# Reordering the opening of a fused transformer block: last context rows, query projection and folds

## The edit

The spreading of the last context rows is cut from four batches to two: batches 0 and 1 are loaded side by side into row 0 of a cleared 128x512 tile, and one product with a tile of ones spreads them; batches 2 and 3 are loaded by two broadcast DMAs. The warming products start as soon as the identity is built. Each query sum gets a PSUM bank to itself, and the query weights stay one load. The bias load moves to ScalarE's queue, and the loads of key weights and context change places. All four folds run before the first scores, the small bias products go between the first scores, and VectorE and ScalarE follow that order. On VectorE the first maxima of the second batch come before the low parts of the first batch's probabilities; the copy qb goes away.

```diff
@@ -54,15 +54,13 @@
 PIECES = 3
 BKD = 130
 
-SCORES_IN = ((0, 0), (0, 1), (1, 0), (0, 2), (0, 3), (1, 1), (1, 2), (1, 3))
-
 
 HIGH_AT = ((), ((0, 0),), ((0, 1), (0, 2)), ((1, 0), (1, 1)))
 HIGH_AFTER = {1: ((5, 1), (5, 2)), 2: ((6, 0), (6, 1)), 3: ((6, 2), (7, 0)), 4: ((7, 1), (7, 2)),
               5: ((8, 0), (8, 1)), 6: ((8, 2), (9, 0)), 7: ((9, 1), (9, 2))}
 
 
-WARM = {"start": 4, "norm": 8, "features": 7, "mask": 1, "halves": 1, "divide": 3, "copy": 2, "center": 4}
+WARM = {"start": 4, "spread": 1, "norm": 8, "features": 7, "mask": 1, "halves": 1, "divide": 3, "copy": 2, "center": 4}
 
 QX_BY = {"vector": ((0, 4), (4, 8)), "scalar": ((7, 8), (2, 4)), "pool": ((4, 7), (0, 2))}
 
@@ -148,13 +146,12 @@
         of_head = sb("of_head", [P, LH // KC])
         zero = sb("zero", [P, 1])
         eps_sb = sb("eps_sb", [P, 1])
-        sel4 = sb("sel4", [NB, NB, P])
+        ones = sb("ones", [P, P])
         bq_sb = sb("bq_sb", [P, HP])
         bk_sb = sb("bk_sb", [P, HP])
         bkd = sb("bkd", [P, 2 * BKD])
         bv_sb = sb("bv_sb", [P, HP])
         bo_row = sb("bo_row", [1, D])
-        last_rows = sb("last_rows", [NB, D])
         gate = sb("gate", [P, KC, E])
         gate_h = sb("gate_h", [P, KC, E], F32R)
         gate_l = sb("gate_l", [P, KC, E], F32R)
...
@@ -246,10 +243,10 @@
         fw_h = [at(slot_at[s] + FW * 4, f"fw_h{s}", [P, FW], F32R) for s in range(SLOTS)]
 
         ps = ctx.enter_context(nc.psum_tensor("ps", [P, 8, 512], F32))
-        LAST_BANK = (4, 5)
-        Q_BANK = (1, 2)
+        LAST_BANK = 1
+        Q_BANK = (4, 0)
         FOLD_BANK = (((4, 5), (6, 7)), ((1, 2), (3, 0)))
-        QB_BANK = 0
+        QB_BANK = 7
         S_BANK = 4
         PT_BANK, U_BANK = (1, 2), (3, 0)
         ATT_BANK = ((4, 5), (6, 7))
...
@@ -357,28 +356,23 @@
         def made_fold(g, dt, odd):
             return ps[:, FOLD_BANK[g][dt][odd], :].rearrange("p (h b q) -> p h b q", h=4, q=T)
 
-        def made(b, t):
-
-            return SCORES_IN.index((b, t)) + 1 if b < 2 else QT * b + t + 1
-
         def biases(b, t):
 
-            return t + 1 if b == 0 else QT + 2 * (b - 1) + t // 2 + 1
+            return max(t, 1) if b == 0 else QT + 2 * (b - 1) + t // 2
 
         block = ctx.enter_context(nc.Block())
 
-        IDENT, SELECT, EPS_READY, PADS, ALL_MASKS = 2, 4, 6, 9, 14
+        IDENT, ONES, EPS_READY, PADS, ALL_MASKS = 2, 3, 5, 8, 13
 
 
         @block.sync
         def _(sp):
             sp.dma_start(x[:], a["x"]).then_inc(ld["x"], 16)
-            sp.dma_start(wq[:], a["wqT"]).then_inc(ld["wq"], 16)
-            sp.dma_start(bq_sb[:], a["bq"]).then_inc(ld["bq"], 16)
-            for i in range(2):
+            sp.dma_start(wq[:], a["wqT"]).then_inc(wq_ld, 16)
+
+            def load_wk(i):
                 w = slice(4 * i, 4 * i + 4)
                 sp.dma_start(wk[:, w], a["wk"][:, w]).then_inc(wk_ld[i], 16)
-            sp.dma_start(bk_sb[:], a["bk"]).then_inc(ld["bk"], 16)
 
             def load_ct(b):
                 sp.dma_start(ct[:, b], a["ctxT"][b]).then_inc(ct_ld[b], 16)
@@ -387,14 +381,22 @@
                 sp.dma_start(cn[:, b], a["ctx"][b, 0:KT * P, :].rearrange("(k p) d -> p k d", p=P)
                              ).then_inc(cn_ld[b], 16)
 
+            def spread_last(b):
+                sp.dma_start(cn_last[:, b], a["ctx"][b, NK - 1].partition_broadcast(P)).then_inc(cn_ld[b], 16)
+
+            load_wk(0)
             load_ct(0)
+            load_wk(1)
+            sp.dma_start(bk_sb[:], a["bk"]).then_inc(ld["bk"], 16)
             load_ct(1)
             load_cn(0)
             load_ct(2)
             load_cn(1)
+            load_ct(3)
             load_cn(2)
-            load_ct(3)
+            spread_last(2)
             load_cn(3)
+            spread_last(3)
             sp.dma_start(fw_raw[0][:], a["ffn"][:, 0:FW]).then_inc(fw_ld[0], 16)
             sp.dma_start(wv[:], a["wvT"]).then_inc(ld["wv"], 16)
             sp.dma_start(bv_sb[:], a["bv"]).then_inc(ld["bv"], 16)
@@ -434,9 +436,7 @@
             st.link(nc.gpsimd.memset(ident[:], 0.0))
             st.link(nc.gpsimd.affine_select(out=ident[:], in_=ident[:], compare_op=ALU.not_equal, fill=1.0,
                                             base=0, pattern=[[-1, P]], channel_multiplier=1))
-            st.link(nc.gpsimd.memset(sel4[:], 0.0))
-            st.link(nc.gpsimd.affine_select(out=sel4[:], in_=sel4[:], compare_op=ALU.not_equal, fill=1.0,
-                                            base=0, pattern=[[-1, NB], [0, P]], channel_multiplier=1))
+            st.link(nc.gpsimd.memset(ones[:], 1.0))
             st.link(nc.gpsimd.memset(zero[:], 0.0))
             st.link(nc.gpsimd.memset(eps_sb[:], LN_EPS))
             st.link(nc.gpsimd.memset(bkd[:], 0.0))
@@ -476,7 +476,7 @@
                 split(ct_h[s][:], ct_l[s][:], ct[:, b], ct_split, 2 * (b - 1))
 
             def split_cn(b):
-                pool.wait_ge(cn_ld[b], 16)
+                pool.wait_ge(cn_ld[b], 16 if b < 2 else 32)
 
                 nc.gpsimd.tensor_tensor(cn[:, b], cn[:, b], cn_last[:, b, None, :].broadcast_to([P, KT, D]),
                                         ALU.subtract).then_inc(cn_split, 1)
@@ -497,12 +497,12 @@
 
             keep_last(0)
             split_ct(1)
-            pool.wait_ge(last_copied, 2)
+            pool.wait_ge(last_copied, 1)
             split_cn(0)
             split_ct(2)
             split_cn(1)
+            split_ct(3)
             split_cn(2)
-            split_ct(3)
             split_cn(3)
             pool.wait_ge(ld["gate"], 16)
             split(gate_h[:], gate_l[:], gate[:], gate_ready, 0)
@@ -537,7 +537,10 @@
                 nc.scalar.activation(lnt[:, n, 0:1], ln_v[:, n:n + 1], ACT.Exp, scale=-0.5).then_inc(ln_y, 1)
 
 
-            act.dma_start(last_rows[:], a["ctx"][:, NK - 1, :]).then_inc(ld["last"], 16)
+            act.wait_ge(pad_clear, 1)
+            act.dma_start(last_pad[0:1, :].rearrange("o (b d) -> o b d", d=D),
+                          a["ctx"][0:2, NK - 1, :].rearrange("(o b) d -> o b d", o=1)).then_inc(ld["last"], 16)
+            act.dma_start(bq_sb[:], a["bq"]).then_inc(ld["bq"], 16)
             nc.scalar.preload_act_table_set("natural_log_exp_and_others")
             act.wait_ge(masks, EPS_READY)
 
@@ -547,11 +550,9 @@
                 copy(xT[:, 0, :], ps[:, ROWS_BANK[n][0], 0:P]).then_inc(xT_ready["scalar"], 1)
 
             guess(0)
+            act.wait_ge(last_made, 1)
+            copy(cn_last[:, 0:2, :], ps[:, LAST_BANK, :].rearrange("p (b d) -> p b d", d=D)).then_inc(last_copied, 1)
             copy_rowsT(0)
-            for i in range(2):
-                act.wait_ge(last_made, i + 1)
-                copy(cn_last[:, 2 * i:2 * i + 2, :], ps[:, LAST_BANK[i], :].rearrange("p (b d) -> p b d", d=D)
-                     ).then_inc(last_copied, 1)
 
             def fold_copies(g, dt):
 
@@ -583,11 +584,8 @@
             fold_copies(0, 0)
             fold_copies(0, 1)
             fold_copies(1, 0)
-            exp(0, 0)
-            exp(0, 1)
             fold_copies(1, 1)
-            exp(0, 2)
-            exp(0, 3)
+            exps(0)
             for b in range(NB):
                 for k in range(KT):
 
@@ -731,6 +729,7 @@
                 dve.wait_ge(xT_made, KC * n + 2)
                 V.tensor_copy(xT[:, 1, :], ps[:, ROWS_BANK[n][1], 0:P]).then_inc(xT_ready["vector"], 1)
 
+            V.memset(last_pad[:], 0.0).then_inc(pad_clear, 1)
             dve.wait_ge(ld["x"], 16)
             layernorm(0, x[:])
             copy_rowsT(0)
@@ -741,7 +740,7 @@
             dve.wait_ge(ld["bq"], 16)
             for i in range(2):
                 dve.wait_ge(q_made, i + 1)
-                V.tensor_tensor(q[:, 4 * i:4 * i + 4, :], bank3(Q_BANK[i], 4),
+                V.tensor_tensor(q[:, 4 * i:4 * i + 4, :], ps[:, Q_BANK[i]:Q_BANK[i] + 4, 0:P],
                                 bq_sb[:, 4 * i:4 * i + 4, None].broadcast_to([P, 4, P]), ALU.add
                                 ).then_inc(q_ready, 1)
 
@@ -753,11 +752,10 @@
             def query_bias():
 
                 dve.wait_ge(qb_made, 2)
-                V.tensor_copy(qb[:], ps[:, QB_BANK, P:P + NB * QT].rearrange("p (b t) -> p b t", t=QT)
-                              ).then_inc(qb_ready, 1)
+                made = ps[:, QB_BANK, P:P + NB * QT].rearrange("p (b t) -> p b t", t=QT)
+                st.link(V.tensor_scalar(qbs[:], made, SCALE, None, ALU.mult))
+                V.scalar_tensor_tensor(qb_left[:], made, -SCALE, qbs[:], ALU.mult, ALU.add).then_inc(qb_ready, 1)
                 dve.wait_ge(qb_ready, 2)
-                st.link(V.tensor_scalar(qbs[:], qb[:], SCALE, None, ALU.mult))
-                st.link(V.scalar_tensor_tensor(qb_left[:], qb[:], -SCALE, qbs[:], ALU.mult, ALU.add))
 
             def maxima(b, i):
 
@@ -765,17 +763,19 @@
                 tt = slice(2 * i, 2 * i + 2)
                 banks = slice(S_BANK + 2 * i, S_BANK + 2 * i + 2)
```

(147 more changed lines are left out.)

## The program it belongs to

```python
# x (32, 32, 256), context (32, 257, 256); 16 heads of 64; all float32
def xattn(queries, keys, values):            # keys = values = context
    q = (queries @ Wq.T + bq).reshape(b, nq, H, D_K).transpose(0, 2, 1, 3)
    k = (keys @ Wk.T + bk).reshape(...).transpose(0, 2, 1, 3)
    v = (values @ Wv.T + bv).reshape(...).transpose(0, 2, 1, 3)
    att = softmax(einsum('bhqd,bhkd->bhqk', q, k) / sqrt(64))
    return einsum('bhqk,bhkd->bhqd', att, v)... @ Wo.T + bo
x = x + xattn(layernorm(x), context, context)
x = x + causal_linear_attention(layernorm(x))     # 16 heads of 16
x = x + moe(layernorm(x))                         # 8 experts, top 2, and a shared one
```

## Baseline

| | |
|---|---|
| median of 3 runs | 117.95 us (117.86 to 126.3) |
| profiled execution: its own time | 117.9 us |
| its span (slowest core, core 2) | 116.2 us; cores 114.5 to 116.2 |
| TensorE products / weight loads busy | 104.9 us (90%) / 92.8 us (80%) |
| VectorE / ScalarE / GpSimd busy | 58.7 (50%) / 62.4 (54%) / 78.3 us (67%) |
| chain that ended last, by engine | TensorE 70%, VectorE 22%, issue 2%, ScalarE 2% |

### One profiled run, no edit

One profiled execution on the slowest core, in us unless ns is written; L12 is line 12 of the kernel. 1 busy time (PEld: TensorE's weight loads), 2 busy tenths in 40 slices (PEclk: granted clock), 3 DMA queues, 4 the chain that ended last, 5 costly groups with the idle time before them and its releaser, 6 DMA issues.

```text
span 116.2 us, 2431 instructions; the slowest of 8 cores (114.5 to 116.2 us)
## 1 busy us (share of the span) xinstructions
PE 104.9 (90%) x938; PEld 92.8 (80%) x938; DVE 58.7 (50%) x163; ACT 62.4 (54%) x141; POOL 78.3 (67%) x76
## 2 busy tenths in 40 slices
PE   0998999968789999999999796999999999999990
PEld 0867998856667989888788683878989999999980
DVE  0601227867696877961114487457973444223431
ACT  4104009453364769897921299472738687664520
POOL 6500169999006979398999038999705999999800
PEclk9999999999999999999999999999999999999999
DMA  2999999999994000730199999930000850000001
GB/s 61 144 252 248 340 280 255 331 340 266 353 350 175 16 3 3 254 158 0 51 289 263 327 282 301 378 152 0 6 0 0 292 205 0 6 0 0 0 0 48
DMA packets 4853, 18.66 MB, mean 161 GB/s; under 512 B 997, under 2 KB 2282, under 8 KB 3178
## 3 DMA queue, kind: packets, MB, share of 16 engines
q1 hardware_dynamic: 4834, 18.51, 51.1%
q10 hardware_dynamic: 8, 0.00, 0.0%
HBM read 18.38 MB, written 0.13 MB: 159 GB/s over the span
## 4 chain that ended last, share of the span: by engine, by line
PE 70%; DVE 22%; issue 2%; ACT 2%; POOL 1%; POOLq 0%
PE ps L957 6%; PE ps L990 6%; PE ps L959 5%; PE ps L958 5%; PE ps L1238 4%; PE ps L1243 4%; PE ps L1237 4%; PE ps L1037 4%; PE ps L1077 4%; PE ps L965 3%; PE ps L978 3%; PE ps L1148 3%; DVE pr L786 3%; PE ps L1253 3%; PE ps L1091 3%; PE ps L1009 3%
## 5 line engine op out<-in xcount | busy, mean ns | idle before, releaser
L495 POOL TENSOR_TENSOR fw_l<-fw_raw,fw_h 128x768 fp32r<-128x768 f32 (+2 forms) x30 | 50.1, 1704 | 7.5 <-ACT fw_h L524 7.5
L524 ACT ACTIVATE fw_h<-fw_raw 128x768 fp32r<-128x768 f32 (+2 forms) x30 | 21.9, 791 | 0.0
L1237 PE MATMUL ps<-fw_h,x_h 128*128 128x384 f32 (+1 forms) x38 | 13.4, 354 | 0.2 <-ACT x_h L524 0.2
L931 DVE TENSOR_TENSOR hT_l<-ps,hT_h 128x384 fp32r<-128x384 f32 (+1 forms) x10 | 5.3, 530 | 16.3 <-ACT hT_h L524 16.2
L1238 PE MATMUL ps<-fw_l,x_h 128*128 128x384 f32 (+1 forms) x38 | 12.7, 335 | 0.0
L965 PE MATMUL ps<-ident 128*128 128x128 f32 x60 | 9.2, 301 | 2.9 <-POOL sel L438 2.9
L965 PEld LDWEIGHTS ps<-ident 128*128 128x128 f32 x60 | 8.5, 211 | 3.6 <-POOL sel L438 2.9
L566 ACT ACTIVATE ps<-ps,mx 128x257 f32<-128x257 f32 x16 | 7.1, 445 | 7.3 <-DVE mx L777 4.5
L667 ACT ACTIVATE sg<-ps,lnt 128x384 f32<-128x384 f32 (+1 forms) x10 | 5.4, 554 | 8.0 <-PE ps L1243 6.2
L1243 PE MATMUL ps<-fw_h,x_l 128*128 128x384 f32 (+1 forms) x38 | 9.7, 337 | 0.0
L461 POOL TENSOR_TENSOR cn_h<-cn,zero 128x512 fp32r<-128x512 f32 x4 | 4.2, 1038 | 7.5 <-PE ps L959 7.3
(11 more groups left out here) (154 smaller groups left out, 252.0 us busy)
## 6 DMA issues: line engine op xcount, KB each, us to landing
fw_raw<-in_ffn SPq DMA_DIRECT2D x9, 1152.0 KB, 12.7
ct<-in_ctxT SPq DMA_DIRECT2D x4, 258.0 KB, 10.5
wq<-in_wqT SPq DMA_DIRECT2D x1, 1024.0 KB, 8.1
wk<-in_wk SPq DMA_DIRECT2D x2, 512.0 KB, 10.0
cn<-in_ctx SPq DMA_DIRECT2D x4, 256.0 KB, 10.8
wv<-in_wvT SPq DMA_DIRECT2D x1, 1024.0 KB, 15.9
wo<-in_woT SPq DMA_DIRECT2D x1, 1024.0 KB, 19.7
lw<-in_lwT SPq DMA_DIRECT2D x1, 1024.0 KB, 22.2
```

Source lines behind the costliest of these rows:

```text
L495: nc.gpsimd.tensor_tensor(fw_l[s][:, w], fw_raw[s][:, w], f32(fw_h[s][:, w]), ALU.subtract).then_inc(fw_low, 1)
L524: return nc.scalar.activation(dst, src, ACT.Identity)
L1237: mm(dst, x3_h[:, kc, :], weights(fw_h, kc), start=kc == 0, stop=False)
```

## Timing with the edit

Change in run time: +7.8%.

The changed kernel takes 126.98 us in the median of four runs (126.79 to 127.27) against 117.91 us in the median of four for the kernel before; the ratio is 1.078 (95% interval 1.074 to 1.081). It was forecast at 116.3 us, with a range of 114.8 to 117.9 us.

A forecast was written before the change was run, and what follows sets the result against it. Up to about 36 us no single engine was taken to bound the kernel; behind it TensorE runs nearly full. Terms 0.2 + 2.3 - 0.9 = 1.6 us gave 116.3 us, 114.8 to 117.9 in 8 of 10 cases.

The forecast's parts named there:

- a gain at the opening: Before the query products: of 2.7 us only 0.1 to 0.4 count; 0.2 us enters the sum.
- a gain by the new order: Folds, scores and maxima up to about 36 us: 2.3 us won, 0.9 us taken back.
- Its one way to the slow side: Slow TensorE pace lasts through the folds, adding four times 1.16 us: about 121.0 us; slower by over 2% given 0.07.
- The opening: Up to the query products: xT there near 7 us, over 2 us sooner, but query weights land only at 9.3 us.
- the pace of the query products: Query products on TensorE: their 6.41 us stay, as separate banks take no column away and a longer idle stretch precedes them.
- The middle: Folds to second-batch maxima: VectorE waits of 1.54 and 1.05 us shrink, 2.3 us together; later first exponentials cost 0.9 us.

The follow-up runs named there:

- an execution of 337 us: The changed kernel unaltered, on a later occasion: its profile was of an execution of 337.4 us, while the other nine runs took 116.5 to 118.0 us.

## Looking back

### Why the prediction was wrong

**The main cause.** The change was forecast at 116.3 us and measured at 126.98 us, because the clock granted to TensorE fell from 1.00 to 0.81 between 18 and 21 us, on all eight cores, and stayed there to the end. From the transposes of the second batch's probabilities on, where TensorE's instructions are the same as before, the slowest core needed 88.7 us instead of 79.8: 8.9 of the 9.4 us by which the span grew. TensorE's busy time behind 36 us rose from 74.8 to 85.8 us and that of the other engines did not. The same kernel in two later series, on two chips, took 117.5 and 117.4 us; in the profile with 117.3 us the clock came back to 1.00 after 4 to 15 us, and the last stretch took 115.6 - 35.5 = 80.1 us.

**The step that failed: the clock, which had no term.** The forecast added a gain at the opening and a gain by the new order, and held TensorE's granted clock at 1.00 under any order of the work, because it had read 1.00 in every slice before. Nothing tested that. Its one way to the slow side was TensorE staying at its slow start pace through the folds, at 121.0 us. That did not come: the folds ran in 4.2 us on the slowest core and in 3.8 to 4.4 us on the others, against 4.4 us before. The slow level that came was another, 0.81, it began 1 to 6 us behind the start of the folds, and it lasted for the rest of the kernel.

**What brings the clock down.** The changed order around the folds, as far as it was tried. With all four folds in a row 0.81 appeared in four profiles, with the last rows loaded behind or ahead of the query weights and with separate or shared banks for the query sums; a fifth profile, of an execution of 337 us, shows no drop and is left aside. With a wait between the first two and the last two folds it appeared in none of three profiles. Three folds in a row in the kernel before left it at 1.00, but for two cores in one run of ten. The link is not strict: with the last rows loaded ahead of the weights two of the eight cores never fell to 0.81, and on three cores of the first measurement the clock fell only behind the folds, in the first scores. The wait also rests TensorE for 2.2 us, so the runs do not tell "four folds in a row" from "a long stretch of folds and scores without a rest". The Trainium skill says, in "TensorE: Matmul & The Clock Gate", under "Seeing it yourself", that a peak-current limiter takes a whole die to 13/16 of 2.4 GHz once three of its cores run dense matmuls, and holds it while the load lasts. By that rule the trace agrees on the level (0.81) and on the length in the first measurement; but the kernel before runs TensorE 90% busy on eight cores and read 1.00 in most of its runs, in the later profile the clock came back while TensorE was busy throughout (2.00 of the 2.00 us around it), and in that run with the early load two cores of a die were at 0.81 for 4.6 us and the two others were not. So here the load alone decides neither the fall nor its length.

**What stays open.** Why the clock stayed down in the first measurement and came back in the later series. All four runs of the first measurement agree, and so do the runs of each later series, the one of 337 us aside, which speaks for the chip or the occasion and not for chance in single runs. Which chip the first measurement had is not on record. The kernel before had one run of 126.3 us of its four there, against 117.4 to 124.4 us in 46 later runs, so the occasion may have been one in which the clock stays down more easily. The pause was not tried where the drop lasts.

**The opening: right in the limit, wrong in the arrival.** It was forecast that the transposed rows would be ready near 7 us and the query products would then wait for their weights, at 9.3 us, for a gain of 0.1 to 0.4 us. They began at 13.2 us on the slowest core, 3.5 us later than before. The load of the last rows now waits for a memset and is issued 0.25 us behind the megabyte of query weights instead of 0.4 us ahead of it, and it landed with them, at 9.75 us. The prediction counted the product and not the load that feeds it. With that one load put ahead of the weights the product ran at 3.5 us on the slowest core, the query products waited 2.8 us for the weights and began at 9.3 us, just as forecast, and the kernel took 115.5 us, 2.3% less than before. That edit also moved the load to another queue; but the kernel before issued it from the same queue as the changed one, ahead of the weights, and had it by 4.9 us, which points to the order of the two loads and not to the queue. The Trainium skill ("DMA: Bandwidth & Descriptors", "Queues, rings and completion order") states that a DMA engine takes turns between the queues that it has work for, packet by packet. By that rule one would expect a 2 KB load on a queue of its own to pass the weights; the trace differs, as it landed 8.25 us after its issue, and what held it is not shown.

**A term that was not there: the pace of the query products.** The prediction held their 6.41 us fixed and expected an idle stretch to make them no faster. They took 5.16 us on the slowest core and 3.8 to 5.1 us on the others, against 5.0 to 6.4 us before. This gives back 1.3 us of the late start. The clock rows read 1.00 in this stage in both kernels; only the products' own times show the pace, and the runs do not show what sets it.

**The middle: right in mechanism, and its size agrees by luck.** Expected were 2.3 us won by the order on TensorE and VectorE and 0.9 us paid back, net 1.4. The wait of 1.54 us for the third scores shrank to 0.17 us, and that of 1.05 us for the copied probabilities to 0.17 us. In the later profile with 117.3 us, the stretch from the start of the query products to the last normalized probabilities of the second batch took 22.9 us (12.93 to 35.78) against 26.6 us (9.76 to 36.35); 2.2 us of the 3.7 are the query products' pace, and 1.5 are the middle. But that middle ran at 0.81 for most of its length. On the two cores of the run with the early load that stayed clear of 0.81 the way from the first fold to the same place took 17.8 us, against 20.1 to 20.7 us on the cores before: 2.3 to 2.9 us won at a clock of 1.00, and part of it lost again to the drop.

### What to carry to other kernels

When work is packed tighter on TensorE on all cores, read the granted clock of every core after the change before reading anything else: a drop to 0.81 can cost more behind the change than the reordering wins in it, and a kernel that shows it in few of its runs is no proof that its successor will. Repeat such a result on another chip and at another time before a verdict on the code. And when a tiny load is put behind a wait, look at which large load is issued in between: issued 0.7 us later, behind the weights, it took 8.25 us to landing here, against at most 4.1 us before.

### What the runs showed of the hardware

- The granted clock has a level of 0.81 between 0.50 and 1.00. In the run with shared banks it held for the same length, 15.07 us, on all four cores of one die, though it began at 19.9 to 20.7 us; on the other die it held for 4.4 us on two cores and 5.2 us on the two others.
- A rest of 2.2 us between two dense stretches left five of sixteen cores at 0.50 for 3.4 us behind it, and the others at 1.00; with the last rows loaded early as well it was four of eight. What decides which cores is not shown. Filling the gap with useful work would be the thing to try; it was not.
- A granted clock of 1.00 in the profile does not mean full pace. The same 32 query products took between 3.8 and 6.7 us on cores with 1.00 in that stage, and the four folds, 3.8 us on most cores, took 13.4 us in the execution of 337 us, again with 1.00.
